# Values of the last two expert tiles through the matrix engine, the others through an array of their own, and output by tile pairs

## The chip, the cores and the metric

One Trainium2 chip, and of it one core. Five engines work side by side and meet only through semaphores: TensorE (PE, matrix products), VectorE (DVE), ScalarE (ACT), GpSimd (POOL) and SyncE (SP), which here does nothing but issue transfers. The metric is the time of one execution on the device, in microseconds (us), and the lower the better.

## The reference, cut to what matters

The input is 4 sequences of 1024 tokens with 192 channels. A convolution, a maximum over pairs, a two-dimensional Fourier transform and a layer norm give 4 x 512 tokens of 192 channels. Attention is added to them. Then comes a mixture of 8 experts, with one expert per token, and from its output one *value* per token is taken, which runs a recurrence along the sequence:

```python
probs = softmax(x @ Wg + bg)
comb = one_hot(argmax(probs), E) * max(probs)
h = gelu(x @ W1[e] + b1[e]);  y = h @ W2[e] + b2[e]       # for each expert e
ffn_out = sum over e of y * comb
v = clip(ffn_out @ Wv + bv, -3, 3)                        # one value per token
scores = sigmoid(x @ Wm + bm);  mask = scores >= the 204th largest of its sequence
gr, gi = diagonal of (T - i)^-1                           # T tridiagonal, v on its diagonal, ones beside it
feats = clip(stack([gr, gi]) * mask, -10, 10)
out = h + ffn_out + bk_scale * (feats @ Wo + bo)
```

The diagonal comes from two continued fractions, one from the left and one from the right, so no token's feature is known before all values of its sequence are.

## The kernel before, in words

**Front and attention** (four sequences, the first 300 us) are not touched. Tokens are then sorted by expert: each token's row of 192 normalised channels, its probability and its token number are scattered to a place in `tokens_by_expert` in DRAM (L554). There are 23 tiles of 128 places, and each tile holds tokens of one expert; places without a token carry a row number behind the real ones.

**The expert tiles** run on all engines in a pipeline. SP loads a tile (L470, L471); PE turns it (L1431) and multiplies it with W1 (L1441, L1445); ACT applies the gelu (L690); PE multiplies with W2 (L1455, 12 passes). DVE runs `copy_out` (L997 to L1010): it adds the bias (L1002), multiplies with the probability (L1005), copies the row numbers to `target` (L1007), and forms the value by a product and sum with Wv (L1009), which it puts behind the 192 channels as column 193 of the tile `ys`. DVE also fetches the weights of the tile three further on (`fetch_w1`, L985 to L988) and counts higher scores for the mask (L994). POOL waits for the value, and stores the 193 columns of all 128 rows to `ffn_by_token` by an indirect transfer (L561). `ys` has two buffers, so `copy_out` of a tile waits until the store of the tile two before has landed.

**The recurrence** works on *lanes*: 2048 tokens are 64 lanes of 32 consecutive tokens, and each lane stands twice, forward and backward, in 128 partitions. When the stores of all 23 tiles have landed, SP loads the values as `v_raw`, 64 lanes x 32 steps (L512), by gathering the column 193 of 2048 rows, four bytes each. PE copies the lanes to both directions by one product (L1506, `both_ways`), which releases DVE's scan (L1056 on), four combining levels between PE and DVE (L1510 to L1101), the fractions, and the features (L1161). Behind `v_raw` SP loads the 192 channels by token (`x_all`, L515), which DVE adds to `h_all` between the levels (L1101).

**The end**: PE multiplies the features with Wo for 8 pairs of token tiles (L1536), first `i = 0` of the four sequences and then `i = 1`, and signals a sequence when its `i = 1` is done. DVE adds the eight results to `h_all`, sequence by sequence (L1170), and SP stores each sequence, 384 KB, after its two additions (L520).

The order of the work is written out by hand; each engine has its own list, and nothing else reorders it.

## Time and profile before

| | |
|---|---|
| median of 3 runs | 480.63 us (476.02 to 480.88) |
| the profiled execution | 479.44 us |
| its span, first to last instruction | 477.4 us |
| PE busy | 405.6 us, 85% |
| DVE busy | 288.1 us, 60% |
| ACT busy | 160.5 us, 34% |
| POOL busy | 79.0 us, 17% |
| mean granted TensorE clock | 0.901 |

The profile is of one execution, and its times count from the first instruction. "PE" is a matrix product, "PEld" the load of its weights, "SPq" and the like the issue of a transfer. A row's line number is a line of the kernel. What a row waited for stands behind it in square brackets. The clock is given as a share of 2.4 GHz, so 0.50 is the lower of its two levels, 1.2 GHz.

### The profile page before, as it was taken

The page shows a single profiled execution, that of the slowest core. Times are in us where ns is not written, and L with a number is a line of the kernel's source. Part 1 is how long each engine was busy: PE and PEld are TensorE (multiplying, and loading weights), DVE is VectorE, ACT ScalarE, POOL GpSimd, SP SyncE. Part 2 cuts the span into 40 slices and gives each one's busy share as a digit, 9 for nine tenths or more (in the row PEclk, how much of TensorE's full clock was granted, in tenths as well). Part 3 has the DMA queues.
Part 4 walks back from the last instruction along what each step waited for, and adds up shares of the span by engine and source line. Part 5 has one row for each costly group of instructions (what it writes and reads, how often), then busy time and mean ns, then how long its engine had stood idle before and what let it go on. Part 6 is the DMA issues. An engine that isn't in the chain of part 4 may idle for free.

```text
span 477.4 us, 7726 instructions
## 1 busy us (share of the span) xinstructions
PE 405.6 (85%) x2570; PEld 283.7 (59%) x2571; DVE 288.1 (60%) x896; ACT 160.5 (34%) x307; POOL 79.0 (17%) x120
## 2 busy tenths in 40 slices
PE   6889897897988889988989799958899999995172
PEld 3465455523748235656238743847889999994151
DVE  5975844596794895984614426524545656553584
ACT  1000140393400765103943268015334344341000
POOL 1000000142000250001410025710412222122000
PEclk9989998998995999978999879967899999999566
DMA  8287049200592001820005891540432121212504
GB/s 234 56 275 266 1 117 245 67 1 2 144 239 47 2 1 58 234 73 0 2 9 157 202 391 55 192 127 19 141 63 55 42 58 39 58 36 67 132 0 132
DMA packets 30546, 48.21 MB, mean 101 GB/s; under 512 B 12932, under 2 KB 26756, under 8 KB 28916
## 3 DMA queue, kind: packets, MB, share of 16 engines
q1 hardware_dynamic: 28276, 43.90, 32.5%
q0 software_dynamic: 1872, 3.86, 2.4%
q8 instruction: 16, 0.26, 0.2%
q10 hardware_dynamic: 368, 0.07, 0.1%
q14 instruction: 14, 0.11, 0.1%
HBM read 37.65 MB, written 12.45 MB: 105 GB/s over the span
## 4 chain that ended last, share of the span: by engine, by line
PE 54%; DVE 22%; ACT 7%; issue 6%; POOL 5%; DMA 4%; SPq 0%; ACTq 0%; DVEq 0%; POOLq 0%
PE att L1455 9%; PE ring L1441 7%; DVE wide L734 6%; PE ring L1445 4%; ACT probs L599 4%; PE ring L1245 4%; PE ring L1196 4%; PE ring L1315 4%; PE att L1325 3%; PE ring L1221 3%; PE ring L1226 2%; POOL probs L544 2%; POOL tokens_by_expert L554 2%; PE misc L1366 2%; DVE x2T L824 2%
## 5 line engine op out<-in xcount | busy, mean ns | idle before, releaser
L544 POOL TENSOR_SCALAR_AFFINE_SELECT probs<-probs 128x256 f32<-128x256 f32 (+1 forms) x72 | 38.3, 537 | 255.7 <-ACT probs L599 255.7
L599 ACT ACTIVATE probs<-ring,ones 128x1024 f32<-128x1024 f32 (+2 forms) x72 | 64.9, 972 | 19.5 <-PE ring L1315 19.4
L734 DVE SCALAR_TENSOR_TENSOR wide<-w,wdw,wide 96x512 f32<-96x512 f32 x78 | 58.1, 798 | 0.6
L1455 PE MATMUL att<-w,probs 128*128 x276 | 49.0, 328 | 0.7 <-DVE probs L1002 0.7
L1455 PEld LDWEIGHTS att<-w,probs 128*128 128x128 f32 x276 | 44.3, 190 | 1.3 <-issue 1.0
L1315 PE MATMUL ring<-w1b 128*128 128x512 bf16 (+3 forms) x192 | 37.3, 310 | 6.7 <-ACT probs L599 5.8
L1325 PE MATMUL att<-probs,va 128*32 128x512 f32 (+3 forms) x384 | 36.4, 445 | 4.8 <-POOL probs L544 3.7
L1315 PEld LDWEIGHTS ring<-w1b 128*128 128x128 bf16 x192 | 13.3, 99 | 41.3 <-ACT probs L599 36.0
L561 POOL DMA_INDIRECT ffn_by_token<-probs,target x23 | 23.1, 1006 | 76.1 <-DVE probs L1009 75.8
L690 ACT ACTIVATE probs<-ring,q_area 128x128 f32<-128x128 f32 x72 | 19.9, 376 | 34.4 <-PE ring L1445 18.2
L1002 DVE TENSOR_TENSOR probs<-att,oT 128x192 f32<-128x192 f32 x23 | 8.2, 358 | 38.4 <-PE att L1455 37.7
L1196 PE MATMUL ring<-wide,wpw 96*96 96x512 f32 x64 | 28.9, 598 | 1.9 <-DVE nz L737 1.9
L690 ACT ACTIVATE probs<-ring,k_area 128x128 f32<-128x128 f32 x66 | 18.2, 376 | 26.5 <-PE ring L1445 23.8
L1374 PE MATMUL att<-w,probs 96*96 96x512 f32 x42 | 18.4, 593 | 3.3 <-DVE probs L974 3.3
L1441 PE MATMUL ring<-xsT,q_area 128*128 128x128 f32 x144 | 21.2, 304 | 0.0
L1196 PEld LDWEIGHTS ring<-wide,wpw 96*96 96x96 f32 x64 | 10.0, 163 | 17.7 <-issue 15.4
L1178 PE MATMUL att<-idle 128*128 128x256 bf16 x140 | 19.5, 299 | 1.2 <-POOL idle L527 1.2
L554 POOL DMA_INDIRECT tokens_by_expert<-x_all,pos_i x16 | 15.5, 968 | 28.7 <-DVE x_all L939 24.2
L1441 PEld LDWEIGHTS ring<-xsT,q_area 128*128 128x128 f32 x144 | 19.5, 215 | 0.7
L787 DVE TENSOR_TENSOR y<-y,ring 128x380 f32<-128x380 f32 x4 | 2.2, 551 | 29.0 <-ACT y L583 29.0
L1245 PE MATMUL ring<-xnT,wq 96*96 96x512 f32 x32 | 16.4, 660 | 3.3 <-ACT xnT L623 3.3
L1325 PEld LDWEIGHTS att<-probs,va 128*32 128x32 f32 x384 | 8.1, 108 | 18.1 <-POOL probs L544 16.6
(284 smaller groups left out, 726.9 us busy)
## 6 DMA issues: line engine op xcount, KB each, us to landing
w1b<-q_parts SPq DMA_DIRECT2D x16, 384.0 KB, 5.7
w1b<-k_parts SPq DMA_DIRECT2D x16, 384.0 KB, 9.7
w<-in_w SPq DMA_DIRECT2D x1, 4608.0 KB, 15.1
w<-in_x SPq DMA_DIRECT2D x4, 768.0 KB, 8.0
w1a<-in_w1a SPq DMA_DIRECT2D x1, 3072.0 KB, 10.1
q_parts<-q_area SPq DMA_DIRECT2D x24, 96.0 KB, 2.1
k_parts<-k_area SPq DMA_DIRECT2D x24, 96.0 KB, 2.1
tokens_by_expert<-in_empty_rows SPq DMA_DIRECT2D x1, 2231.0 KB, 11.5
```

Of the source, the lines that this page charges most:

```text
L544: nc.gpsimd.affine_select(diag, diag, [[0, len(UNITS[n][1])], [1, P]], ALU.is_ge, minus_one, base=0, channel_multiplier=-1).then_inc(p_rea ...
L554: nc.gpsimd.indirect_dma_start(xs_dram, bass.IndirectOffsetOnAxis(pos_i[:, i:i + 1], 0), x2_all[:, i, :], None).then_inc(s_scatter[n], 16)
L561: nc.gpsimd.indirect_dma_start(ffn_dram, bass.IndirectOffsetOnAxis(target[slot][:], 0), ys[slot], None).then_inc(s_ys[slot], 16)
L599: nc.scalar.activation(squares(n), bank[:, :, 0:N - P * j], ACT.Square, bias=ones[:, 0:1], scale=0.25).then_inc(sq_done, 1)
L690: nc.scalar.activation(hT[slot][:, c, :], ring[slot][:, c % 2, P * (c // 2):P * (c // 2) + P], ACT.Gelu_apprx_tanh, bias=b1_col[slot][:, c ...
L734: ins = nc.vector.scalar_tensor_tensor(dst, src, w, dst, ALU.mult, ALU.add)
L1196: last = nc.tensor.matmul(ring[o][0:DC, half, :], wpw[:, c, DC * o:DC * o + DC], outer_inner(conv[:, c, :], half), start=(c == 0), stop=(c ...
L1245: last = nc.tensor.matmul(ring[r][0:DC, o, :], w[:, c, DC * o:DC * o + DC], xnT[0:DC, c, :], start=(c == 0), stop=(c == 1))
L1315: last = nc.tensor.matmul(bank[:, at, 0:N - P * j], k_stack[:, h, P * j:P * j + P], q_stack[:, h, P * j:N], start=True, stop=True)
L1325: last = nc.tensor.matmul(att[g][QUAD * q:QUAD * q + QUAD, P * j:N], va[:, j, h, :], squares(n)[:, at, :], start=(j == 0), stop=(j == NT - 1))
L1441: nc.tensor.matmul(out[c], w1_wide[slot][:, P * c:P * c + P], xsT[slot][:, 0, :], start=(c < 2), stop=False)
L1455: last = nc.tensor.matmul(att[2][:, 0:D], hT[slot][:, c, :], w2[:, bass.ds((e * HC + c) * D, D)], start=(c == 0), stop=(c == HC - 1))
```

## The change

The values get an array of their own in DRAM, `v_dram`, 4 bytes per token row. It is zeroed at the start, from the tile `idle`, which holds zeros. POOL stores a tile's 192 channels as soon as they are weighted, and then, for the first 21 of the 23 tiles, its 128 values by a second indirect transfer. The load of `v_raw` waits for those 21 tiles alone, and reads 64 runs of 128 bytes.

The values of tiles 21 and 22 reach the lanes through PE. Each scattered row carries two more numbers, its lane (row // 32) and its step (row % 32); an empty place has lane -1 or lies outside. `spread` builds for such a tile a matrix `own_lane` (128 places x 128 lane directions, a one where the place belongs to the lane, in either direction) and a matrix `own_value` (128 places x 32 steps, a one at the step). The second is multiplied with the values, and PE adds the product of both to the product that turns the lanes, in the same bank, which is now `att[1]` in place of `misc`.

At the end PE signals each of its eight products, DVE adds all `i = 0` and then all `i = 1`, and eight stores of 192 KB each go out, the even sequences from SP and the odd ones from ACT.

```diff
-ROW = D + 2
+ROW = D + 4
+ROUTE = slice(D + 1, D + 4)
-        ffn_dram = dram("ffn_by_token", (B * N + SLOT_TILES * P, D + 1))
-        v_lanes = ffn_dram[0:B * N, D:D + 1].rearrange("(c l) one -> c (l one)", l=LCH)
+        ffn_dram = dram("ffn_by_token", (B * N + SLOT_TILES * P, D))
+        v_dram = dram("value_by_token", (B * N + SLOT_TILES * P, 1))
+        lane_ids = cnt[:].rearrange("p e t -> p (e t)")
+        own_lane = [ap[:].rearrange("p e t -> p (e t)") for ap in (incl, excl)]
+        own_value = [key[:].rearrange("p t e -> p (t e)")[:, LCH * i:LCH * i + LCH] for i in range(2)]
+        v_lanes = v_dram[0:B * N, :].rearrange("(c l) one -> c (l one)", l=LCH)
+        IN_DRAM = SLOT_TILES - 2
+        def store_out(eng, odd):
+            for i in range(2):
+                for b in range(odd, B, 2):
+                    eng.wait_ge(out_ready, B * i + b + 1)
+                    first = NT * b + 2 * i
+                    eng.dma_start(t["out"][P * first:P * first + 2 * P, :].rearrange("(n p) d -> p n d", p=P),
+                                  h_all[:, first:first + 2, :]).then_inc(s_out, 16)
...
+            sp.wait_ge(idle_zeroed, 1)
+            sp.dma_start(v_lanes, idle[0:B * CH, 0:2 * LCH].bitcast(F32)
+                         ).then_inc(s_vzero, 16)
...
+            load(lane_ids, "lane_ids", s_ids)
             sp.wait_ge(mask_ready, 1)
             sp.dma_start(wof, t["wof"]).then_inc(s_wof, 16)
             sp.wait_ge(lg_done, B)
             sp.dma_start(x2T[0:B * CH, 0, 0:2 * P + 4], t["row_tab"]).then_inc(s_rows, 16)
+            sp.wait_ge(s_ys[0], 32 * TILE_PAIRS)
+            sp.wait_ge(s_ys[1], 32 * (TILE_PAIRS - 1))
+            sp.dma_start(v_raw[0:B * CH, :], v_lanes).then_inc(s_lane, 16)
             sp.wait_ge(mt_copied, 1)
             sp.dma_start(mask_l[:], mask_t[:]).then_inc(s_mask, 16)
-            sp.wait_ge(s_ys[0], 16 * (TILE_PAIRS + 1))
-            sp.wait_ge(s_ys[1], 16 * TILE_PAIRS)
-            sp.dma_start(v_raw[0:B * CH, :], v_lanes, allow_slow_non_contiguous=True).then_inc(s_lane, 16)
+            sp.wait_ge(s_ys[0], 32 * TILE_PAIRS + 16)
+            sp.wait_ge(s_ys[1], 32 * (TILE_PAIRS - 1) + 16)
...
-            for b in range(B):
-                sp.wait_ge(out_ready, 2 * b + 2)
-                sp.dma_start(t["out"][N * b:N * b + N, :].rearrange("(n p) d -> p n d", p=P),
-                             h_all[:, NT * b:NT * b + NT, :]).then_inc(s_out, 16)
-            sp.wait_ge(s_out, 16 * B)
+            store_out(sp, 0)
+            sp.wait_ge(s_out, 16 * 2 * B)
@@ POOL, store_slots
-                pool.wait_ge(vc_ready, i + 1)
+                pool.wait_ge(ys_ready, i + 1)
                 nc.gpsimd.indirect_dma_start(ffn_dram, bass.IndirectOffsetOnAxis(target[slot][:], 0),
-                                             ys[slot], None).then_inc(s_ys[slot], 16)
+                                             ys[slot][:, 0:D], None).then_inc(s_ys[slot], 16)
+                if i < IN_DRAM:
+                    pool.wait_ge(vc_ready, i + 1)
+                    nc.gpsimd.indirect_dma_start(v_dram, bass.IndirectOffsetOnAxis(target[slot][:], 0),
+                                                 ys[slot][:, D:D + 1], None).then_inc(s_ys[slot], 16)
+            pool.wait_ge(s_vzero, 16)
@@ ACT, behind its last tile
+            store_out(act, 1)
@@ DVE
-                ahead(dve, s_ys[slot], 16 * pair)
+                ahead(dve, s_ys[slot], 32 * pair)
...
+                if i >= IN_DRAM:
+                    dve.wait_ge(vc_ready, i + 1)
+                    V.tensor_scalar(own_value[i - IN_DRAM], own_value[i - IN_DRAM], ys[slot][:, D:D + 1], None, ALU.mult
+                                    ).then_inc(lane_ready, 1)
+            def spread(i):
+                part = i - IN_DRAM
+                at_lane, at_step = meta[:, i, 2:3], meta[:, i, 3:4]
+                if part == 0:
+                    dve.wait_ge(s_ids, 16)
+                one = own_lane[part]
+                st.mark(V.tensor_scalar(own_value[part], lane_ids[:, 0:LCH], at_step, None, ALU.is_equal))
+                st.then(V.tensor_scalar(one, lane_ids[:, ::-1], at_lane, None, ALU.is_equal))
+                st.then(V.scalar_tensor_tensor(one, lane_ids, at_lane, one, ALU.is_equal, ALU.add))
...
+                if i >= IN_DRAM - 1:
+                    spread(i + 1)
...
-            for b in range(B):
-                dve.wait_ge(ft_done, b + 1)
-                for i in range(2):
+            for i in range(2):
+                for b in range(B):
+                    dve.wait_ge(ft_done, B * i + b + 1)
@@ PE
-            pe.wait_ge(ys_copied, SLOT_TILES)
             pe.wait_ge(s_scan, 16)
             pe.wait_ge(s_lane, 16)
-            nc.tensor.matmul(misc[:, 256:256 + LCH], both_ways, v_raw[0:B * CH, :], start=True, stop=True
-                             ).then_inc(lanes_turned, 1)
+            nc.tensor.matmul(att[1][:, 256:256 + LCH], both_ways, v_raw[0:B * CH, :], start=True, stop=False)
+            for i in range(2):
+                pe.wait_ge(lane_ready, i + 1)
+                last = nc.tensor.matmul(att[1][:, 256:256 + LCH], own_lane[i], own_value[i], start=False, stop=(i == 1))
+            last.then_inc(lanes_turned, 1)
+            pe.wait_ge(ys_copied, SLOT_TILES)
...
-                    if i == 1:
-                        last.then_inc(ft_done, 1)
+                    last.then_inc(ft_done, 1)
```

The first place where it moves instructions is PE's list behind the last expert tile. `misc` and `att` are banks of PSUM, `xn` holds the table `both_ways`, `incl` and `excl` the two `own_lane`, `key` the two `own_value`. Before:

```order
L1499 MATMUL misc<-ident,mask 16x128 [waits mask_ready]
L1506 MATMUL misc<-v_raw,xn 128x32 [waits lanes_loaded,scan_tables_loaded,expert_out_copied]
L1510 MATMUL att<-xn,ident 128x16
L1512 MATMUL att<-lm,xn 128x16 [waits lane_products_ready]
```

and with the change:

```order
L1543 MATMUL misc<-ident,mask 16x128 [waits mask_ready]
L1547 MATMUL att<-v_raw,xn 128x32 [waits lanes_loaded,scan_tables_loaded]
L1550 MATMUL att<-key,incl 128x32 [waits last_values_in_lanes]
L1550 MATMUL att<-key,excl 128x32 [waits last_values_in_lanes]
L1555 MATMUL att<-xn,ident 128x16 [waits expert_out_copied]
L1557 MATMUL att<-lm,xn 128x16 [waits lane_products_ready]
```

Two products are added, and the wait for the last tile is now one for its value on chip.

The second place is DVE's list from the end of tile 21 to the first instruction of the scan. Before:

```order
L1009 ISA y,probs<-probs,wvrow 128x192 [waits expert_out_weighted]
L1009 ISA probs 128x1
L998 TENSOR_LOAD te_i
L998 ISA x2
L1002 ISA [waits down_done,expert_out_stored0]
L1002 TENSOR_TENSOR probs<-att,oT 128x192
```

and with the change:

```order
L1037 ISA probs 128x1
L1041 TENSOR_SCALAR key<-key,probs 128x32 [waits v_col_ready]
L1050 TENSOR_SCALAR key<-cnt,meta 128x32
L1051 TENSOR_SCALAR excl<-cnt,meta 128x128
L1052 SCALAR_TENSOR_TENSOR excl<-cnt,meta,excl 128x128 [waits dve_step]
L1026 TENSOR_LOAD te_i [waits dve_step]
L1026 ISA x2
L1030 ISA [waits down_done,expert_out_stored0]
L1030 TENSOR_TENSOR probs<-att,oT 128x192
L1033 TENSOR_SCALAR probs<-probs,meta 128x192 [waits expert_out_copied]
```

Four operations stand between the value of tile 21 and the copy of tile 22. The three of `spread` stand also between tile 20's last count and the mask, one tile earlier, and one product with the values stands behind tile 22.

The third place is the end of SP's list. Before:

```order
L508 DMA mask_l<-mask_t 64x1x32 [waits mask_t_copied]
L512 DMA v_raw<-ffn_by_token 64x32x1 [waits expert_out_stored1,expert_out_stored0]
L515 DMA x_all<-ffn_by_token 128x4x192 [waits x2_transposed]
L515 DMA x_all<-ffn_by_token 128x4x192 x3
L520 DMA out<-h_all 128x4x192 [waits output_ready] x4
```

and with the change:

```order
L418 DMA cnt<-in_lane_ids 128x128
L526 DMA wide<-in_wof 128x768 [waits mask_ready]
L528 DMA x2T<-in_row_tab 64x260 [waits logits_done]
L531 DMA v_raw<-value_by_token 64x32 [waits expert_out_stored1,expert_out_stored0]
L533 DMA mask_l<-mask_t 64x1x32 [waits mask_t_copied]
L539 DMA x_all<-ffn_by_token 128x4x192 [waits x2_transposed,expert_out_stored1,expert_out_stored0]
L539 DMA x_all<-ffn_by_token 128x4x192 x3
L412 DMA out<-h_all 128x2x192 [waits output_ready] x4
```

`v_raw` now stands ahead of `mask_l`, and `x_all` has the wait for the last stores. ACT's list ends with four such stores of its own.

## Rows read from the trace of the kernel before

**Rows 1.** Busy time by stage: engines with their instructions, granted clock, DMA share, GB/s.

```profile
345.00:431.88 86.88, 86.33 (x716) 79.90 (x715) 47.54 (x182) 35.78 (x130) 18.28 (x19) 1.00 0.22 49
440.17:447.00 6.83, 1.14 (x4) 1.00 (x4) 1.31 (x9) 0.00 (x0) 0.01 (x1) 0.55 0.59 122
```

**Rows 2.** The chain that ended last: start, length, what (all in us).

```profile
438.11 0.33 DVE y L1009
439.21 2.39 DMA ffn_by_token<-probs,target
441.63 3.11 DMA v_raw<-ffn_by_token
444.87 0.62 PE misc L1506 x2
445.52 0.24 DVE v L1056
...
468.34 0.61 PE ring L1536 x2
...
469.64 0.54 DVE h_all L1170
```

**Rows 3.** Instructions in order of time, POOL: a scatter, and the stores of tiles 19 and 20.

```profile
299.66 0.96 POOL L554 DMA_INDIRECT tokens_by_expert<-x_all,pos_i  x1 [0.30 <-issue]
427.31 1.02 POOL L561 DMA_INDIRECT ffn_by_token<-probs,target  x1 [3.56 <-DVE probs L1009]
431.88 0.96 POOL L561 DMA_INDIRECT ffn_by_token<-probs,target  x1 [3.55 <-DVE probs L1009]
```

**Rows 4.** In order of time, DVE around tiles 20 to 22, and two operations of like shape.

```profile
408.52 0.56 DVE L985 COPY q_area<-w1a 128x768 f32 x1 [0.39 <-issue]
430.63 0.15 DVE L1007 CAST target<-meta 128x1 int32<-128x1 f32 x1
431.82 0.17 DVE L1048 TENSOR_SCALAR mask<-pos 128x16 f32<-128x16 f32 x1
435.44 0.08 DVE L1009 DVE_READ_ACCUMULATOR2_ANT probs<- 128x1 f32 x1
437.34 0.36 DVE L1002 TENSOR_TENSOR probs<-att,oT 128x192 f32<-128x192 f32 x1 [1.82 <-PE att L1455]
446.08 0.18 DVE L1060 TENSOR_SCALAR vv<-v 128x32 f32<-128x32 f32 x1
466.96 0.35 DVE L1165 TENSOR_SCALAR xp<-misc,onecol 128x128 f32<-128x128 f32 x1 [0.80 <-PE misc L1528]
```

**Rows 5.** DMA to landing, minimum, median, maximum: first of mask_l, then of x_all.

```profile
DMA to landing us min/median/max: 1.8/1.8/1.8
...
DMA to landing us min/median/max: 4.4/4.8/5.7
```

**Rows 6.** Busy time by stage again, behind the last store and around v_raw.

```profile
440.00:441.00 1.00, 0.00 (x0) 0.00 (x0) 0.00 (x0) 0.00 (x0) 0.18 (x1) 0.91 0.29 91
443.00:445.00 2.00, 0.13 (x1) 0.16 (x1) 0.00 (x0) 0.00 (x0) 0.00 (x0) 0.50 0.84 39
```

**Rows 7.** In order of time: a 64-column product at full clock, x_all, an addition.

```profile
442.22 3.01 SPq L515 DMA_DIRECT2D x_all<-ffn_by_token  x4
454.33 0.95 DVE L1101 TENSOR_TENSOR h_all<-h_all,x_all 128x768 f32<-128x768 f32 x1
463.37 0.33 PE L1522 MATMUL misc<-fa,xn 128*64 128x64 f32 x2 [1.75 <-DVE fa L1140]
```

**Rows 8.** In order of time, the first and the last store of the output.

```profile
470.67 0.38 SPq L520 DMA_DIRECT2D out<-h_all  x1
473.45 0.37 SPq L520 DMA_DIRECT2D out<-h_all  x1
```

**Rows 9.** Busy time by stage, the output, and the clock within L1536.

```profile
468.00:468.50 0.50, 0.50 (x8) 0.36 (x5) 0.00 (x0) 0.00 (x0) 0.00 (x0) 0.63 0.00 0
471.50:476.50 5.00, 0.00 (x0) 0.00 (x0) 1.93 (x5) 0.00 (x0) 0.00 (x0) 0.50 1.00 311
```

More of the change, by code:

```diff
@@ L1588, in layouts @@
     o["empty_rows"][:, D + 1] = B * N + np.arange(SLOT_TILES * P)
-    o["token_row"] = (P * np.arange(TT)[None, :] + p[:, None]).astype(f)
+    o["empty_rows"][:, D + 2] = -1
+    row = P * np.arange(TT)[None, :] + p[:, None]
+    o["token_row"] = np.stack([row, row // LCH, row % LCH], 2).astype(f)
+    o["lane_ids"] = np.broadcast_to(np.arange(2 * B * CH).astype(f), (P, 2 * B * CH)).copy()
     shifts = [((p[:, None] + 2 ** i == p[None, :]) & (p[None, :] % CH >= 2 ** i)).astype(f) for i in range(LEVELS)]
```

11 lines of the change are left out of this document (7 added, 4 removed).

## The prediction

> **What bounds the kernel now.** I read the busy times by stage first. While the expert tiles run, PE works 86.33 of 86.88 us [rows 1]: no other engine sets the pace there, and what DVE, POOL or a queue is given there costs nothing as long as it fits between PE's steps. Behind the tiles it is the reverse: in the 6.83 us from 440.17 on PE works 1.14 us and DVE 1.31 us [rows 1], so everything waits for transfers.
>
> Then the chain of waits, for what fills that gap [rows 2]. The last tile's value is formed from 438.11 on and is done at 438.45; POOL's store starts at 439.21 and takes 2.39 us to land; `v_raw` is issued at 441.63 and takes 3.11 us; PE turns the lanes at 444.87, and the scan on DVE starts at 445.52. So 7.1 us lie between the last value on chip and its first use. From there the path runs almost only through DVE and short products to the output.
>
> Last I read the output. The four products with `i = 0` are through when the next ones start, at 468.34, yet DVE's first addition starts at 469.64, after the `i = 1` product of the first sequence [rows 2]. The first store is issued at 470.67 and the last at 473.45 [rows 8], and from 471.5 to 476.5 the DMA engines are busy all the time at 311 GB/s [rows 9]. The end is thus set by when the first store starts and by 1.57 MB at that rate, not by the last addition.
>
> **Values of the last tiles through PE.** The new path has two arms, and the later one counts.
>
> The arm on chip: tile 22's value is complete at 438.45 (the 438.11 + 0.33 of [rows 2]). One DVE operation of 128x32 multiplies it into `own_value`; a row of that shape takes 0.18 [rows 4]. With its start that gives 438.7. PE's last product follows. The two passes of the product of `v_raw` took 0.62 [rows 2] with the clock at 0.50 [rows 6]; a 64-column product at full clock took 0.33 [rows 7]. The clock was still full for most of the microsecond from 440 on [rows 6], some 3 us after PE's last real work, so I take 0.33, and keep 0.62 as the other end. With 0.1 for the signals both ways the scan starts at **439.2** (439.5 at the slow clock).
>
> The arm through DRAM: the value store of tile 20 must be landed. Its row store waits for the copy of the row numbers, which starts at 430.63 [rows 4], no longer for the value; at the present distance from release to start (438.45 to 439.21 in the last tile, 0.77) it starts at about 431.5, against 431.88 now [rows 3]. A second transfer follows 0.96 + 0.30 later [rows 3], so the value store starts at 432.8. A store takes 2.39 from there to landing [rows 2]: 435.2. Then `v_raw`: now 2048 pieces of four bytes, 3.11 us, with the DMA engines 84% busy for 39 GB/s [rows 6]; changed, 64 pieces of 128 bytes, as many and as large as those of `mask_l`, 1.8 us [rows 5]. That gives 437.0, and 438.3 at the old 3.11. PE is free at 437.2 and needs the lanes at about 438.4, so this arm is hidden by 1.4 us, or by almost nothing at its slow end. Ahead of `v_raw` SP has `wof`, which waits for the mask; the mask moves from 431.82 [rows 4] to about 432.9, before 435.2.
>
> Gain: 445.52 - 439.2 = **6.3 us**, and 6.0 with the slow clock.
>
> **What is added beside it.** DVE, tile 20: three operations before the mask, bounded by 0.18 and 0.35 for 128x32 and 128x128 [rows 4], 0.9 in all. The copy of tile 21 starts at 434.4 (its value is read at 435.44 [rows 4], and copy to read are 437.34 to 438.4 in tile 22), 1.5 us behind the new mask, and the register load takes 0.39 of it [rows 4]: covered. DVE, tile 21: its value is done at 435.52, four operations at 0.2, 0.2, 0.35 and 0.35 and the register load of 0.39 end at 437.1, and PE releases the copy at 437.3, after 1.82 us of idle time on DVE now [rows 4]. Covered by 0.2 us; if the operations take a quarter more, 0.1 us is lost. I take 0.
>
> POOL, per tile: two transfers, 2 x 1.26 = 2.5 us in a period of 4.57 (427.31 to 431.88) [rows 3]. Nothing on PE's path waits for POOL but the reuse of `ys`. The value store starts at 432.8 for tile 20, and the copy two tiles on would at the steady period stand at 430.0 (0.6 before its 430.63 [rows 4]) + 9.2 = 439.2: it may take 6.4 us to land, against 2.39. For tile 22 itself, whose pace is faster, it may take 4.0 (432.8 to 436.8). Taken: 0.
>
> The load of `lane_ids`, the zeroing and the wider rows: SP is idle at each of those places, and a few elements more in a copy of 12 to 36 are below 0.05 us. I take 0.05 for the sum of them.
>
> **What is late next.** `x_all` is issued at 442.22 [rows 7] and lands 4.4 to 5.7 us later [rows 5], the last of the four, issued half a microsecond before 445.2, at about 449.5; its first addition stands at 454.33 [rows 7]. In the changed kernel that addition moves to 448.0. The last rows are stored 0.4 us earlier and `v_raw` no longer stands ahead of it, so the issue moves to 441.3, and its transfers no longer queue behind 2048 small pieces. The first sequence should be in by 446 and the last by 448.5, against needs of 448.0 and 451.7. Covered by 2 us, and by 1 if nothing but the issue moves. This is the cover that a larger gain would use up.
>
> **Additions by pairs, eight stores.** The first addition can start at 468.4 in place of 469.64, and the first store after one addition of 0.54 in place of two: it is issued at 469.0 against 470.67, so 1.65 us sooner. Each next addition follows after 0.47 us (eight of them take the 3.8 us from 469.64 to the last store's issue at 473.45), that is 197 KB per 0.47 us, more than the 311 GB/s that the DMA engines take; they stay full, and the end moves with the first store. By the other bound, the last addition ends at 472.2 against 473.4, 1.2 us sooner, and its store is half as large. Gain **1.65 us**, between 1.2 and 1.9. The four issues from ACT cost nothing, since ACT has nothing else left.
>
> A rule weighs against this part: the Trainium skill, DMA: Bandwidth & Descriptors, under Bandwidth, gives 0.95 us for 64 KB and 6.15 us for 1 MB and advises transfers of a megabyte. Read one after another, an estimate from that page puts eight stores of 192 KB at 1.6 us each, 13 us, and would turn the gain into a loss of 8. Here four stores of 384 KB flowed together at 311 GB/s [rows 9], where the same reading would give 10.6 us for them, so the trace speaks against reading it that way.
>
> **Sum.** 6.3 + 1.65 - 0.05 = 7.9 us. The profiled execution took 479.44 us (its span 477.4 and 2.0 around it), which gives 471.5. The median of the runs is 480.63, 1.2 higher, and would give 472.7. I name the middle, **472.1**.
>
> **Rivals.**
> *The DRAM arm ends last.* Storing single values of four bytes to 128 scattered rows is in no row. From below its price is the 2.39 of a row store; for small pieces, 2048 of them kept 16 DMA engines busy for about 1.8 us, 14 ns each, so eight per engine add 0.1. From above I take the longest landing of a load here, 5.7 [rows 5]: 438.5, then 3.1 and 0.6, and the scan starts at 442.2. The first gain is then 3.3, and the time 479.44 - 3.3 - 1.6 = 474.5. For it speaks that such stores are new; against it the 1.4 us of cover. The Trainium skill, same page, Specifications, says that pieces below 512 bytes are read, modified and written back; that is the same arm, and no row here prices it. Chance 0.13.
>
> *The output gives nothing back.* Stores of half the size from two queues could flow more slowly, as could DVE's reads beside PE's products: only the first term is left, 479.44 - 6.25 = 473.2, and 474 if the flow is 10% slower. Against it speaks that the pieces stay 768 bytes. Chance 0.12.
>
> *Slower than before: the value stores stop the tiles.* `copy_out` waits for two landings per buffer now. Up to 6.4 us for a value store that wait is empty; beyond it each pair of tiles is longer by the excess. To eat the 7.9 us it must be over 7.2, and at 8 us ten pairs lose 16, which gives 487. It would have to take three times the 2.39 of a row store. Chance 0.05.
>
> **How the numbers follow.** The forecast has 0.70. Its own range: the gain runs from 7.2 (slow clock, 1.2 at the end) to 8.3, and the runs of one and the same kernel lie between 476.02 and 480.88, so 468.5 to 473.7. With the rivals, 468.3 to 476.0. A difference of 1%, 4.8 us, is what a measurement of this kernel can tell from none, since its three runs lie 1% apart. Faster by more than that: the forecast, the second rival, and half of the first, less a little for both together: 0.87. Within 1%: 0.08. Slower: 0.05.
>
> **What would show it.** In the chain, the last `own_value` operation should be followed by PE and then by the scan within 0.6 us, with no transfer between; `v_raw` issued near 435.2 and landed before 438.4; the scan's first instruction near 439.2. DVE's copy of tile 22 should still wait for PE, not for DVE itself. The stage of the expert tiles should keep its length. `x_all` should be in before the first of its additions asks for it. The first store should be issued 0.6 us after PE's first four products and the DMA engines be full behind it. I am wrong if the scan waits for `v_raw`, if a copy waits for a store, if `x_all` holds up the levels, or if the flow of the output has holes. The clock is the open point: it fell half-way through the last products (0.63 in the half microsecond from 468.0 [rows 9]), and should it fall before them, the first addition is later by about 0.3.

## The result: slower by 3.9%

The changed kernel takes **499.62 us** (median of 10 runs, 495.19 to 504.72), the kernel before 480.3 (10 runs on the same chip, 475.78 to 482.25). The ratio is 1.0387, with a 95% interval of 1.0335 to 1.0439. The forecast was 472.1, with a range up to 476.0. What came true is the rival with the chance of 0.05: the value stores stop the tiles. Kernels run in faster and slower executions: medians here and below are of all runs, while ratios and their intervals compare the faster ones alone (of the 10 runs, four in e2 and three in e7).

The profiled execution took 501.01 us, its span 499.1. Three lines of its page say where to look, with one of the page of before behind them. Line L1030 is the copy of a tile's result (L1002 before), L1499 the product that waits for it.

```profile
PE 415.3 (83%) x2574; PEld 290.2 (58%) x2575; DVE 289.5 (58%) x904; ACT 160.5 (32%) x307; POOL 99.1 (20%) x141
...
L1499 PE MATMUL att<-w,probs 128*128 x276 | 55.7, 358 | 18.3 <-DVE probs L1030 17.2
L1030 DVE TENSOR_TENSOR probs<-att,oT 128x192 f32<-128x192 f32 x23 | 8.2, 358 | 65.1 <-DMA value_by_token<-probs,target 51.1
```

```profile
L1002 DVE TENSOR_TENSOR probs<-att,oT 128x192 f32<-128x192 f32 x23 | 8.2, 358 | 38.4 <-PE att L1455 37.7
```

DVE stood still for 51.1 us ahead of the 23 copies because the stores of the buffer, the value store being the later of the two, had not landed; before, no copy waited for a store. The view of waits says how often:

```profile
DVE probs L1030 <- DMA value_by_token<-probs,target: 51.1, 15, 8.4
DVE probs L1030 <- PE att L1499: 13.3, 6, 5.0
```

Fifteen of 23 copies wait for a value store. The profile gives no landing for a value store of this kernel, so I read its time off the copies that it releases: from its start to such a copy pass 6.2 to 10.5 us, 7.8 at the median, where the prediction had 2.39 with 5.7 as its upper end. (The view of all transfers of the value array gives 6.3 as a median and 10.0 as the longest. These are the zeroing of the array with 10.0 us, the load of `v_raw` with 2.6, and the middle of the two; no value store is among them. The expectations below quote the 6.3, and such mixed medians of later runs.) For long stretches the chain of waits (start, length, what) has hardly a product of the expert tiles in it. Shown are its value stores with their waits, the load and the additions; the steps between are left out:

```profile
368.65 8.78 DMA value_by_token<-probs,target
380.33 8.95 DMA value_by_token<-probs,target
392.17 6.09 DMA value_by_token<-probs,target
401.15 10.37 DMA value_by_token<-probs,target
414.42 8.68 DMA value_by_token<-probs,target
...
453.18 10.16 DMA value_by_token<-probs,target
463.36 2.64 DMA v_raw<-value_by_token
491.81 1.93 DVE h_all L1214 x4
```

Tile 20 in order of time, on POOL and DVE, shows the mechanism in four rows (start, length, instruction, idle time before it and what ended it):

```profile
451.92 0.96 POOL L582 DMA_INDIRECT ffn_by_token<-probs,target  x1 [2.61 <-DVE target L1035]
453.18 0.95 POOL L586 DMA_INDIRECT value_by_token<-probs,target  x1 [0.30 <-issue]
463.47 0.36 DVE L1030 TENSOR_TENSOR probs<-att,oT 128x192 f32<-128x192 f32 x1 [5.18 <-DMA value_by_token<-probs,target]
467.76 0.24 DVE L1100 TENSOR_SCALAR v<-att,bvcol 64x32 f32<-64x32 f32 x1 [2.72 <-PE att L1550]
```

The copy of tile 22 uses the buffer of tile 20 and starts 10.3 us behind the start of tile 20's value store. The busy times of the stage say the same of PE (engines with their instructions, granted clock, DMA share, GB/s):

```profile
380.00:420.00 40.00, 33.95 (x266) 31.27 (x265) 19.16 (x72) 13.12 (x49) 14.73 (x16) 0.96 0.34 41
```

PE is busy 34 of 40 us, with 6.7 matmuls per us against 8.2 in [rows 1]. The DMA engines are busy for 0.34 of the time and move 41 GB/s; in [rows 1] it was 0.22 and 49 GB/s. More time is spent on fewer bytes.

**Where the time lies.** From the copy of tile 0 to that of tile 22: 100.08 us before (337.26 to 437.34), 129.11 now (334.36 to 463.47), **+29.0**. From there to the end 40.06 before, 35.63 now, **-4.4**. Up to the copy of tile 0, where the change adds only the zeroing and the wider rows, -2.9; the kernels below reach that copy anywhere between 328.9 and 340.1, so I take it as variation between executions. The sum is +21.7, which is the difference of the spans (499.1 - 477.4).

### The profile page after: what moved, and what is told of

It is laid out like the page before. It is cut to its first block, busy times and chain, and to the rows that moved or that the text cites. A ratio compares the mean times of both kernels' runs of the same rounds, so it can differ in the third digit from the quotient of the medians.

```text
span 499.1 us, 7771 instructions
## 1 busy us (share of the span) xinstructions
PE 415.3 (83%) x2574; PEld 290.2 (58%) x2575; DVE 289.5 (58%) x904; ACT 160.5 (32%) x307; POOL 99.1 (20%) x141
## 4 chain that ended last, share of the span: by engine, by line
PE 38%; DVE 20%; DMA 19%; issue 8%; ACT 7%; POOL 7%; SPq 0%; DVEq 0%; ACTq 0%; POOLq 0%
DMA value_by_token<-probs,target 16%; PE ring L1240 4%; PE ring L1359 4%; ACT probs L626 4%; PE ring L1289 4%; PE att L1369 4%; DVE wide L762 3%; POOL tokens_by_expert L575 3%; PE ring L1265 2%; PE att L1499 2%; PE ring L1270 2%; POOL probs L565 2%; PE misc L1410 2%; POOL ffn_by_token L582 2%; PE att L1418 2%
## 5 line engine op out<-in xcount | busy, mean ns | idle before, releaser
L1499 PE MATMUL att<-w,probs 128*128 x276 | 55.7, 358 | 18.3 <-DVE probs L1030 17.2
L1499 PEld LDWEIGHTS att<-w,probs 128*128 128x128 f32 x276 | 49.7, 209 | 20.1 <-issue 20.0
L1030 DVE TENSOR_TENSOR probs<-att,oT 128x192 f32<-128x192 f32 x23 | 8.2, 358 | 65.1 <-DMA value_by_token<-probs,target 51.1
L1222 PE MATMUL att<-idle 128*128 128x256 bf16 x140 | 21.1, 314 | 1.2 <-POOL idle L548 1.2
L1418 PE MATMUL att<-w,probs 96*96 96x512 f32 x42 | 20.1, 637 | 2.2 <-DVE probs L1002 2.2
L586 POOL DMA_INDIRECT value_by_token<-probs,target x21 | 20.1, 958 | 6.4 <-issue 6.4
L1485 PE MATMUL ring<-xsT,k_area 128*128 128x128 f32 x132 | 18.8, 296 | 0.6 <-ACT xsT L709 0.6
L1222 PEld LDWEIGHTS att<-idle 128*128 128x128 bf16 x140 | 15.5, 113 | 6.0 <-issue 1.8
## 6 DMA issues: line engine op xcount, KB each, us to landing
w1a<-in_w1a SPq DMA_DIRECT2D x1, 3072.0 KB, 10.3
```

What stands on the lines that cost most here:

```text
L1222: nc.tensor.matmul(bank[:, 0:2 * P], idle[:, 0:P], idle[:], start=True, stop=True)
L1485: nc.tensor.matmul(out[c], w1_wide[slot][:, P * c:P * c + P], xsT[slot][:, 0, :], start=(c < 2), stop=False)
L1499: last = nc.tensor.matmul(att[2][:, 0:D], hT[slot][:, c, :], w2[:, bass.ds((e * HC + c) * D, D)], start=(c == 0), stop=(c == HC - 1))
```

## The experiments

Theory: four-byte pieces written by a store of their own to neighbouring places of a packed array land late, and the reuse of `ys` makes the tiles wait. Rivals: the second POOL transfer per tile costs this whatever it writes; any piece of four bytes does; or the waits come from elsewhere.

**e1, one store.** The values go back into their row's store; the path through PE and the output stay.

```diff
-        ffn_dram = dram("ffn_by_token", (B * N + SLOT_TILES * P, D))
-        v_dram = dram("value_by_token", (B * N + SLOT_TILES * P, 1))
+        ffn_dram = dram("ffn_by_token", (B * N + SLOT_TILES * P, D + 1))
-                                             ys[slot][:, 0:D], None).then_inc(s_ys[slot], 16)
-                if i < IN_DRAM:
-                    ...
+                                             ys[slot], None).then_inc(s_ys[slot], 16)
```

> The change without its second store: POOL stores 193 columns per row in one transfer again (behind the value), v_raw gathers 2048 values of four bytes from column 193, after 21 tiles; tile 21's store waits for that load. All else of the change stays. If the separate value stores are the whole loss, whatever their mechanism: the tiles keep the pace they had before, v_raw lands at about 437.5 and the scan starts near 439.3, and the output ends 1.6 us sooner: 480.3 - 7.8 = 472.5 us. If something else of the change (the wider rows, spread on DVE, the products on PE) carries part of the loss, it stays above 480.

Measured: 472.3 us (4 runs), ratio 0.9839 [0.9759, 0.9919]. The copies of tile 0 and 22 lie 98.77 us apart, and none waits for a store. The loss is the separate store's, and the rest of the change gains. The tail, in order of time:

```profile
432.53 0.36 DVE L1026 TENSOR_TENSOR probs<-att,oT 128x192 f32<-128x192 f32 x1 [0.84 <-PE att L1495]
433.69 0.24 DVE L1037 TENSOR_SCALAR key<-key,probs 128x32 f32<-128x32 f32 x1
433.84 0.38 PE L1543 MATMUL att<-v_raw,xn 64*128 64x32 f32 x2 [1.44 <-DMA v_raw<-ffn_by_token]
434.82 0.24 DVE L1096 TENSOR_SCALAR v<-att,bvcol 64x32 f32<-64x32 f32 x1 [0.71 <-PE att L1546]
```

The scan starts 2.29 us behind the copy of tile 22; before it was 8.18 (437.34 to 445.52). That is 5.9 gained, where 6.3 was predicted. The two arms end together: `v_raw` lands at 433.71, the values on chip are ready at 433.93.

**e2, output only.** The kernel before with the new additions and stores alone (`store_out` on SP and ACT, additions by pairs).

> The kernel before with the changed end alone: additions by pairs, eight stores from SP and ACT. Theory (the flow starts with the first store): 1.65 us less, 478.7. Rival (half-sized stores from two queues flow more slowly): the same as before or slower, 480.3 to 481.

Measured: 478.12 (10 runs), ratio 0.9868 [0.981, 0.9926]. The profile accounts for less: from the copy of tile 22 to the end 38.63 us against 40.06, so 1.4 gained, and 1.8 from the scan's start (30.09 against 31.88), for a term of 1.65 in the prediction. The medians lie 3.3 us apart (478.12 and 481.42), the ratio makes 6.4 of it. What goes beyond 1.8 has no place in the trace; single executions of one kernel differ by more than this.

```profile
468.07 0.59 PE L1543 MATMUL ring<-wide,xp 32*128 32x384 f32 x2 [0.44 <-DVE xp L1172]
469.02 1.02 DVE L1177 TENSOR_TENSOR h_all<-h_all,ring 128x384 f32<-128x384 f32 x2 [1.00 <-PE att L1543]
469.60 3.16 SPq L403 DMA_DIRECT2D out<-h_all  x4
```

The first addition starts 0.95 us behind the start of the products (before 2.27, from 467.37), the first store 0.58 behind it, and from there to the end it is 6.70 us, before 6.73 (470.67 to 477.4).

**e3, values 64 B apart.** The changed kernel, its value array 16 times as long, the row number times 16 as the address. Pieces stay four bytes, POOL's two transfers stay.

```diff
-        v_dram = dram("value_by_token", (B * N + SLOT_TILES * P, 1))
+        v_dram = dram("value_by_token", ((B * N + SLOT_TILES * P) * 16, 1))
-                    nc.gpsimd.indirect_dma_start(v_dram, bass.IndirectOffsetOnAxis(target[slot][:], 0),
+                    nc.gpsimd.indirect_dma_start(v_dram, bass.IndirectOffsetOnAxis(spaced[slot][:], 0),
...
+                V.tensor_scalar(spaced[slot][:], meta[:, bass.ds(i, 1), 1], 16.0, None, ALU.mult
+                                ).then_inc(spaced_ready, 1)
```

Not shown: the zeroing and the load of `v_raw` go to the spaced places too, so `v_raw` gathers 2048 pieces again.

> The change with the value array spaced: each value still is a piece of four bytes, but lies 64 bytes from the next (index times 16, one more DVE operation per tile), and v_raw gathers 2048 pieces. If neighbours in one stretch of 64 bytes hinder each other, the stores land in about 2.7 us instead of a median of 6.3, no copy waits for them, and the time is 473 to 475. If it is the small piece itself, or that it follows another transfer of POOL, it stays at 495 to 502.

Measured: 473.14 (4 runs), ratio 0.9828 [0.9753, 0.9902]. No copy waits for a value store, and `v_raw` is issued 4.22 us behind the start of tile 20's value store, against 10.16 in the changed kernel. For 10 of the 21 value stores the profile gives a landing here, 2.1 to 3.4 us, 2.6 at the median. The spacing takes away the whole loss: neither the size of the piece nor the second transfer was its cause.

**e4, four buffers.** The packed array stays; `ys`, `target` and their semaphores are four in place of two, so that a copy waits for the store of four tiles before.

```diff
-        ys = [probs[:, at + (D + 1) * i:at + (D + 1) * (1 + i)] for i in range(2)]
+        ys = [probs[:, at + (D + 1) * i:at + (D + 1) * (1 + i)] for i in range(4)]
```

> The change with four buffers of ys and target in place of two, so a copy waits for the stores of four tiles before. If the landing is late but stores overlap, the copies stop waiting, the tiles take their 87 us again, and only v_raw is late by the landing of tile 20 (432.8 + 10 + 2.6): scan near 446, time 479. If the stores are worked off one after another at 6.3 us or more each, the copies wait again and the time stays at 490 or more.

Measured: 492.47 (4 runs), neither of the two expectations. The copies wait for PE again, but the landing is long, 8.4 us at the median and 12.9 at most (of the five value stores for which it is given), and the delay turns up ahead of the scan:

```profile
442.48 13.13 DMA value_by_token<-probs,target
455.63 2.30 DMA v_raw<-value_by_token
```

More buffers hide the wait at the copies and hand one landing to the tail: tile 20's value holds back `v_raw` for 13 us. From the copy of tile 0 to that of tile 22 it is still 108.29 us. The 8 us above the 100.1 of before are one event, and no wait for a value store: PE sits idle for 3.38 us until 355.54 for the input of an expert tile, whose load was issued at 347.32, and the copy of tile 4 comes after 7.42 us of idle time of DVE. Behind it PE keeps its pace, 74.02 us busy of the 76 from 364 to 440.

**e5 and e6, 16 B and 32 B apart; e7, 64 B apart in the same 8 KB; e8, pieces of 64 B.** e5 and e6 are e3 with the factors 4 and 8. In e7 the array keeps its size and a row's value goes to place (row % 128) x 16 + row // 128. In e8 each piece is the last 16 numbers of the row's buffer, packed.

> As the spaced array of 64 bytes, but 16 bytes from value to value, so up to four values of one store share a stretch of 64 bytes (in the changed kernel up to sixteen, in the spaced one one). If what hinders is the sharing of a stretch, the median landing lies between 2.7 and 6.3 us, near 3.5, few copies wait, and the time is 475 to 482. If any distance between the pieces were enough, it is as with 64 bytes, 2.7 us and 473.

> The same with 32 bytes, two values to a stretch of 64. If the stretch that hinders has 64 bytes: a little above 2.7 us, time 473 to 476. If it has 32 bytes: no trace of it left, as with 64 bytes.

> The compact array of 4 bytes per value as in the change, 8 KB for all tokens, but in another order: row r lies at (r mod 128) * 16 + r div 128, so neighbouring rows are 64 bytes apart and a store of a tile of neighbouring tokens has at most two values in a stretch of 64; v_raw is gathered by four loads. If neighbours within one store hinder each other: landing 2.7 to 3.5 us and 473 to 476 us. If it is the small region of 8 KB that all small writes meet in, it stays at 6 us and 495 or more.

> The value store writes 64 bytes per row, the last 15 channels and the value, into an array with rows of 64 bytes, so no piece shares a stretch of 64 bytes and none is small; POOL still issues two transfers per tile, and v_raw gathers 2048 values. If sharing is the cause this equals the spaced array: landing 2.7 us, 473 to 474 us. If pieces below 512 bytes cost by themselves, it is slower than the single store (472.3) by several us, and lands later than 3 us.

Measured: 471.82, 474.25 (one run each), 476.38 (10 runs, ratio 0.9818 [0.9778, 0.9857]; the lanes take four loads) and 474.08 (4 runs, 0.9847 [0.9769, 0.9926]). All land in 2.3 to 2.5 us at the median. For e5 I had expected 3.5 us, from the sharing of 64 B: a miss. The size of the array is no cause, the number of pieces is none.

**e9, 8 B apart; e10, shuffled.** e9 is e3 with the factor 2. In e10 the 128 values of a tile of tokens stay in their 512 B, but neighbours lie 32 B apart: every 64 B is as full as in the changed kernel, in another order of arrival.

> The changed kernel with its values 8 B apart instead of 4 B (the array is twice as long, the piece stays 4 B). With 16, 32 and 64 B between the values the landing had a median of 2.4 to 2.7 us, with 4 B 6.3 us. If the trouble is two pieces that meet in one word of some small size, 8 B or less, the landing falls to 2.4 us here too and the time is 470 to 476 us. If the size on which they meet is 16 B, two values still share it: landings of 4 to 6.5 us, the copies wait for the value stores (over 20 us in sum) and the time is 480 to 500 us.

> The changed kernel with the values of one tile of tokens in the same 512 B as before, but neighbours of the row order 32 B apart in it: every 64 B still takes as many of the tile's values as in the changed kernel, only the order in which they arrive is another. (Lanes are loaded by eight transfers, so the tail is longer and does not count.) Theory 1, that pieces that follow one another go to neighbouring addresses: landing about 2.4 us, the copies of the values wait under 5 us in sum, first copy to copy of tile 22 about 100 us. Theory 2, that too many pieces fall into one small region while the others are still under way: landing 5 to 7 us and about 125 us or more between those copies, as in the changed kernel.

Measured (one run each): e9 477.01, landing 4.0 us at the median, copies waiting 4.2 us in sum, which is between its two expectations; e10 487.93, landing 6.2 us, 34.1 us of waits.

```profile
DVE probs L1035 <- DMA value_by_token<-probs,spaced: 34.1, 10, 6.5
DVE probs L1035 <- PE att L1505: 19.5, 11, 2.3
```

Fullness counts even where neighbours do not follow one another. The waits are shorter than with the packed order (34.1 against 51.1 us), so the order may add to it.

**e13, e16, e17, how large the region is.** Sixteen neighbouring values packed in 64 B (e13), 32 in 128 B (e16), 64 in 256 B (e17), these groups 1 KB apart. The place is row // G x 256 + row % G, with G 16, 32 and 64.

> The changed kernel with sixteen neighbouring values packed in 64 B as before, but these groups 1 KB apart: a tile's 128 values fall into eight or nine full groups of 64 B that lie over 8 KB, not within 512 B. So far the landing went with the number of a store's pieces per 64 B and per 512 B alike (16 and 128: 6.3 us; the same shuffled: 4.8; 8 and 64: 4.0; 4 and 32: 2.5). If the group of 64 B is where they meet, nothing changes: landing about 6 us, some 50 us of waits at the copies, about 125 us or more from first copy to copy of tile 22 and a time near 500 us. If it is a larger region (512 B up to 1 KB), each now takes 16 pieces, fewer than with 16 B spacing, and the landing is 2.4 us and the time near 475 us.

> As e13_lines_apart, but 32 neighbouring values packed in 128 B, and these groups 1 KB apart (e13: 16 in 64 B, landing 2.9 us at the median, no copy waited for a value store). If the region in which pieces hinder each other is 512 B, its count is 32 now, as with 16 B spacing: landing 2.5 to 3.0 us, no waits, time 470 to 476 us. If the region is 128 B, it is as full as in the changed kernel: landing 6 us, waits at the copies of some 50 us, time near 500 us.

> The same with 64 neighbouring values packed in 256 B, groups 1 KB apart. If the region is 512 B, the count is 64, as with 8 B spacing, which landed in 4.0 us: 3.5 to 4.5 us here, a few us of waits at the copies, 474 to 480 us. If it is 256 B or less, the landing is 6 us and the time near 500 us. (The lanes are loaded by two transfers.)

Measured (one run each): 473.25, 488.24 and 508.57 us. The waits, first of e16, then of e17:

```profile
DVE probs L1033 <- DMA value_by_token<-probs,spaced: 42.4, 15, 6.4
```

```profile
DVE probs L1034 <- DMA value_by_token<-probs,spaced: 56.5, 16, 8.0
```

e13 has none. All layouts together; "up to" counts the places that a tile of neighbouring rows can fill in 128 B, counted from the start of the value array. "Landing" is the median of the value stores for which the profile gives one (about half of them in most kernels, none in the changed one and in e17), inferred from a semaphore that the two stores of a buffer share; "to `v_raw`" runs from the start of tile 20's value store to the issue of the load that waits for it, and can be read in every kernel with such an array. The kernel before has none and stands for comparison. Times of e5, e6, e9, e10, e13, e16 and e17 are single runs.

| kernel | up to, per 128 B | landing, median | to `v_raw` | copies wait for values | copy 0 to copy 22 | time |
|---|---|---|---|---|---|---|
| before | none | (row store 2.7) | | 0 | 100.1 | 480.3 |
| changed, 4 B apart | 32 | not given | 10.2 | 51.1 | 129.1 | 499.6 |
| e17, 256 B groups | 32 | not given | 8.9 | 56.5 | 135.0 | 508.6 |
| e16, 128 B groups | 32 | 7.3 | 9.4 | 42.4 | 113.0 | 488.2 |
| e10, shuffled | 32 | 6.2 | 6.8 | 34.1 | 117.2 | 487.9 |
| e9, 8 B apart | 16 | 4.0 | 4.6 | 4.2 | 100.2 | 477.0 |
| e13, 64 B groups | 16 | 2.7 | 4.3 | 0 | 100.3 | 473.3 |
| e5, 16 B apart | 8 | 2.5 | 3.6 | 2.3 | 100.1 | 471.8 |
| e6, 32 B apart | 4 | 2.4 | 3.8 | 0 | 100.3 | 474.3 |
| e7, 64 B, in 8 KB | 4 | 2.3 | 3.5 | 2.7 | 98.9 | 476.4 |
| e3, 64 B apart | 2 | 2.6 | 4.2 | 0 | 100.3 | 473.1 |
| e8, 64 B pieces | 2 | 2.4 | 4.0 | 2.4 | 98.9 | 474.1 |

The waits of 2.3 to 2.7 us in e5, e7 and e8, and 3.4 of the 4.2 in e9, are one wait each, at the copy of tile 2. Kernels without a value array have it too: e2 2.4, e12 2.5, e14 3.4 us, there for the row store of tile 0. It says nothing about the layout.

The routing that the reference computes fills these places: expert 6 takes 1866 of 2048 tokens, so a tile holds almost neighbouring rows, 29 of every 32 on average, and the empty places of the others are neighbours too. What parts the slow kernels from the others is the number of pieces in one stretch of 128 B: with 32 it is slow in four layouts, with 16 slightly or not, with 8 or fewer not at all. A region of 64 B is excluded by e13 (full and fast), one of 256 B by e16 against e9, which both put 32 into it (42.4 and 4.2 us of waits), and one of 512 B by e16 against e5, which both put 32 into that (42.4 and 2.3). What in the transfer or the memory makes them wait for each other, no view shows. The count per 128 B is not all of it either: it is the same in the four slow layouts, and yet from copy 0 to copy 22 they take 113.0 to 135.0 us. Why e17 is worse than the packed array, and e16 better, is open.

**e11, e12, e14, e15, the clock in the tail.** In all kernels with the values through PE, the products at the end are slower than in the kernel before. First e1's windows, then e2's:

```profile
436.00:438.00 2.00, 0.00 (x0) 0.00 (x0) 1.73 (x12) 0.00 (x0) 0.71 (x1) 0.65 0.29 99
438.00:442.00 4.00, 0.00 (x0) 0.00 (x0) 3.52 (x22) 0.00 (x0) 0.00 (x0) 0.50 0.60 172
442.00:452.00 10.00, 7.72 (x32) 6.08 (x32) 8.78 (x34) 0.00 (x0) 0.00 (x0) 0.50 0.28 88
452.00:456.00 4.00, 3.06 (x13) 1.97 (x14) 2.77 (x13) 0.00 (x0) 0.00 (x0) 0.50 0.00 0
456.00:458.00 2.00, 1.55 (x8) 1.10 (x11) 0.35 (x1) 0.00 (x0) 0.00 (x0) 0.50 0.00 0
```

```profile
450.00:458.00 8.00, 3.44 (x14) 3.12 (x14) 6.65 (x30) 0.00 (x0) 0.00 (x0) 0.50 0.01 2
462.00:467.00 5.00, 1.95 (x16) 1.19 (x14) 4.07 (x20) 0.00 (x0) 0.00 (x0) 1.00 0.00 0
467.00:469.00 2.00, 1.56 (x16) 1.13 (x20) 0.35 (x1) 0.00 (x0) 0.00 (x0) 0.97 0.00 0
```

In e2 the clock falls to 0.50 (1.2 GHz), comes back to 1.00 ahead of the last products and holds through the first of them; in e1 it falls about 437 and stays. The kernel before, and every one here, already has 14 matmuls of no use behind the scan and 10 ahead of the last products; why the clock comes back there in e2 and not in e1 is open. From the scan's start to the first addition e2 takes 22.81 us, e1 24.18. e12 and e15 are e1 again; e11 adds 22 matmuls of no use ahead of the scan, and e14 38, with 20 in place of 14 behind it:

```diff
             pe.wait_ge(ys_copied, SLOT_TILES)
+            keep_clock(WARM_SCAN)
             for i in range(LEVELS):
```

> e1_one_store (values travel with their row in one store, last two tiles' values through PE) with 22 matmuls of no use ahead of the scan's first product, behind the last lane product, so that TensorE is not idle while the values are copied. In e1 the clock was 0.50 from 442 us on, and the products behind the scan took 1.23, 1.01 and 0.63 us, against 0.72, 0.59 and 0.34 in the kernel before. Theory: TensorE's idle time ahead of the scan costs the clock; with it held the scan's products and the last ones run at 1.00: 1.5 to 2.5 us less than e12, about 469.5 us. Rival: the clock falls all the same in the scan itself, in which TensorE is idle most of the time, and the 22 matmuls give nothing or cost up to 1 us: about 472 us.

> The kernel of e1_one_store, unchanged, on the same chip as e11, to compare the two and to narrow the ratio against the kernel before (0.984 with an interval of 0.976 to 0.992 from 4 runs). Theory: about 472 us, ratio 0.978 to 0.988; if the gain of e1 was a lucky draw, within 0.5% of the kernel before.

> e11_one_store_warm with 38 matmuls of no use ahead of the scan in place of 22, which fills the 3.9 us in which TensorE still sat idle there (443.9 to 447.8 us), and 20 in place of 14 behind the scan. Theory: the idle time before the scan's first shifted product is what costs the clock; it then is 1.00 at the scan's products and the time falls by 1.5 to 2.5 us against e15. Rival: the scan itself, whose products are short and wait for VectorE, lowers the clock; then it falls during the scan or behind it, the last products still take 1.2 and 1.0 us, and the time is that of e15 within 0.5 us.

> The kernel of e1_one_store once more, on the chip of e14, as its partner. About 472.5 us, 0.98 to 0.99 of the kernel before.

Measured: e11 473.65 (6 runs, ratio 0.9761 [0.9663, 0.986]) beside e12 472.84 (6, ratio 0.9876 [0.9819, 0.9932]); e14 471.91 (6) beside e15 474.32 (6, 0.9882 [0.982, 0.9944]). In e11 the clock is 0.70 from 442 to 446, 0.73 from 446 to 450 and 0.50 from then on, and the scan's start to the first addition takes 24.12 us: the added matmuls give nothing there. e14's windows:

```profile
440.00:442.00 2.00, 2.00 (x11) 1.45 (x10) 1.76 (x12) 0.00 (x0) 1.31 (x2) 0.50 0.14 49
442.00:446.00 4.00, 3.63 (x29) 2.97 (x27) 3.49 (x24) 0.00 (x0) 0.00 (x0) 0.86 0.45 131
446.00:450.00 4.00, 1.52 (x11) 1.33 (x11) 3.20 (x13) 0.00 (x0) 0.00 (x0) 0.99 0.92 287
450.00:455.00 5.00, 4.36 (x22) 3.48 (x22) 4.83 (x18) 0.00 (x0) 0.00 (x0) 0.50 0.00 0
455.00:460.00 5.00, 3.53 (x22) 2.27 (x20) 4.17 (x21) 0.00 (x0) 0.00 (x0) 0.82 0.02 3
460.00:465.00 5.00, 4.16 (x20) 2.14 (x20) 1.96 (x6) 0.00 (x0) 0.00 (x0) 0.52 0.00 0
```

The clock comes back during the added matmuls and is 0.99 in the first levels (446 to 450), but falls to 0.50 in the later ones, comes back behind them and falls once more ahead of the last products, which take 1.22 and 1.01 us as in e1. From the scan's start to the first addition it takes 23.83 us, against 24.17 in e12 and 24.22 in e15: 0.35 us of the 1.4 at stake. So filling the idle time before the scan alone doesn't hold the clock; the rival, that it falls in the scan, describes e14. That e14's median lies 2.4 below e15's isn't explained by this: its profiled copy of tile 0 is 2.6 us earlier, and its end is 34.74 us behind the copy of tile 22, e15's 33.86, as its `v_raw` took 4.5 us in place of 3.4.

## Why the prediction was wrong

**The step that failed** is "A store takes 2.39 from there to landing", applied to the value store, with "eight per engine add 0.1" and an upper end of 5.7, and what follows from it, the wait for the reuse of `ys`: "it may take 6.4 us to land, against 2.39 [...] Taken: 0". That wait cost 29.0 us. The 14 ns per piece came from `v_raw`, which reads four-byte pieces a whole row apart; the 5.7 from loads. Neither is a write to neighbouring places of a packed array. The store took 6.2 to 10.5 us where a copy shows it, and what made it late is the packing: 64 B apart the same pieces landed in 2.6 us at the median (e3). Nothing in the trace of before shows such a write, and the range of an operation that no row shows was taken from rows of another kind as if they were its ends.

**The slower rival had the right wait and about the right price.** It said that a wait begins above 6.4 us and that each pair of tiles grows by the excess. With ten pairs, 29.0 us is an excess of 2.9 per pair, a landing of 9.3 us; the chain shows 6.1 to 10.4. Why the store would be so late, the rival didn't say. Its chance came from "three times the 2.39", read as unlikely only because the nearest row was 2.39.

**Small pieces.** e3 and e8 write pieces of 4 and 64 bytes in 2.6 and 2.4 us. The Trainium skill, DMA: Bandwidth & Descriptors, Specifications, says that transfers below 512 bytes are read, modified and written back; if that rule alone set the price, e3 and e8 would be as slow as the packed array, and they are not. The prediction set the rule aside as unpriced; what decides here is how many pieces meet in one stretch. Whether such a write-back is what makes those pieces wait for each other, no run here shows.

**Values through PE.** Predicted 6.3 us, the scan 1.86 behind the copy of tile 22. In e1 it is 2.29 (5.9 gained): the multiplication takes 0.24, not 0.18, and from its end to the scan it is 0.89, not 0.5. The clock was full there, as taken.

**The arm through DRAM** was taken as hidden by 1.4 us, and its own rival had 0.13. In the changed kernel the scan starts 4.29 us behind the copy of tile 22, in every cured one with an array of its own 3.3 us or more: this arm ends last. In e3, without any wait at the copies:

```profile
435.73 4.22 DMA value_by_token<-probs,spaced
439.96 3.15 DMA v_raw<-value_by_token
468.43 1.93 DVE h_all L1218 x4
```

The start of tile 20's value store was right to 0.1 (4.64 us ahead of the copy of tile 22, predicted 4.54); it held back `v_raw` for 4.22 us, not 2.39, `v_raw` took 3.15 with its 2048 pieces, and the scan starts 3.86 us behind the copy of tile 22, which makes 4.3 of the 6.3 us. The load of 64 pieces of 128 bytes took 2.64 in the changed kernel where 1.8 was taken, less than the 3.11 of before.

**Output.** The term was right alone (e2: 1.8 from the scan's start, predicted 1.65) and mis-sized together: 0.54 us in the changed kernel (31.88 against 31.34), 0.4 in e1 (31.48). The prediction named the clock as open at 0.3 us; it stays at half speed through the scan and the last products, and from the scan's start to the first addition e1 takes 1.4 us longer than e2. Changed kernel, in order of time:

```profile
488.45 1.23 PE misc L1573 x4
490.11 1.01 PE ring L1581 x2
491.14 0.62 PE ring L1581 x2
491.81 1.93 DVE h_all L1214 x4
```

The three rows of PE took 0.72, 0.59 and 0.31 in e2, 1.2 us less in sum. In the cured kernels e3, e6, e7, e9 and e13 the end gains almost nothing, 31.75 to 31.80 us from the scan's start, and from the first store to the end they take 7.01 to 7.04, e2 6.70; why the stores take longer there is open. The rule of the Trainium skill, DMA: Bandwidth & Descriptors, Bandwidth, which argues for larger transfers, didn't decide: from the first store to the end 6.70 us in e2 with eight stores, 6.73 before with four.

**Steps that held.** `x_all` was in time: its first addition stands 8.81 us behind the scan's start in e1 (434.82 to 443.63) as before (445.52 to 454.33), and no row of `h_all` waits for a transfer. The added DVE work of tiles 20 and 21 delays nothing: in e1 the copy of tile 22 waits for PE, 0.84 us. "The stage of the expert tiles should keep its length" fell with the value store and holds without it (98.8 to 100.3 us).

**The whole sum** without the packed array: from the copy of tile 22 to the end e1 takes 33.77 us against 40.06, so 6.3 gained where 7.9 was predicted, and the three sets of runs of that kernel have ratios of 0.984, 0.988 and 0.988, some 6 to 8 us. That its first median, 472.3, lies next to the forecast of 472.1 is in part luck: the tail gained 1.6 us less than predicted, and executions differ by more than that. Of the kernels run it and the spaced arrays e3, e7 and e8 are ahead of both the kernel before (ratios of 0.982 to 0.988, no interval reaching 1) and the changed one, and not to be told apart from each other by these runs.

## What to carry to other kernels

Before values are taken out of their rows and packed, look at where the indirect store puts its pieces: how full the fullest 128 B of the array were, not the bytes or the number of pieces, parted late from timely landings here, and it depended on the data's order (almost all tokens went to one expert, so a tile held neighbours). Where an operation is in no row, a buffer that waits for its landing needs a range that reaches past the point where the wait begins, with a chance that isn't taken from the nearest row. A gain measured with the clock at one level need not add to another change that moves idle time: look at the granted clock of the last products after each.

## What the runs showed of the hardware

- Indirect stores of 128 pieces of four bytes landed in 2.3 to 2.6 us at the median where at most 8 lay in 128 B (e3, e5, e6, e7), in 2.7 and 4.0 where up to 16 did (e13, e9), and in 6.2, 7.3 and 8.4 where up to 32 did (e10, e16, e4); the changed kernel's copies came 6.2 to 10.5 us behind such a store.
- The rows' own stores suffer too: 2.7 us at the median before, 4.7 in e10, 5.0 in e16, and 2.4 in e3.
- A store of the rows' 192 channels with the value in the same piece lands in 2.8 us at the median (e1), without the value in 2.4 (e3, e5, e6).
- The stretch from the copy of tile 0 to tile 22 takes either 98.8 to 98.9 or 100.1 to 100.3 us in all undisturbed executions, and two kernels with the same code for the tiles show one each (e12 98.79, e11 100.20). I have no cause for it.
